# One stream of projection pieces across attention's chunks, the rotation's sum on another engine, and first loads in another order

## The chip, the cores and the metric

The kernel runs on the 8 cores of one Trainium2 chip. Each core computes one of the 8 batch rows, and the cores exchange nothing. The metric is the device time in microseconds (us) of the slowest core.

## What is computed

A macaron layer on x of 8 x 4096 x 1024: half a feed-forward layer with experts, attention, and half a feed-forward layer again, each on the layer-normed x.

```python
x = x + 0.5 * _L0_ffn_ref(_layernorm(x, axis=-1), L0_ffn_gate_w, L0_ffn_w1, L0_ffn_w2)
x = x + _L0_attn_ref(_layernorm(x, axis=-1), L0_attn_wq, ...)
x = x + 0.5 * _L0_ffn_ref(_layernorm(x, axis=-1), L0_ffn_gate_w, L0_ffn_w1, L0_ffn_w2)
```

In the FFN each of 8 experts picks the 1024 tokens (of 4096) with the highest gate probability, computes gelu(xin @ w1) @ w2 (1024 to 4096 to 1024), weights the result and adds it to its tokens. Attention is causal with 16 heads of 64; queries and keys are rotated by position.

## The kernel before, in words

Three stages follow one another in one program: FFN a, attention, FFN b. The two FFNs are the same code (emit_ffn); names begin with a_, c_ and b_ in the profile.

**FFN, the front.** 32 tiles of 128 rows are loaded by SP (L257), normalised on DVE (L311, which counts _xn up), written to xn_sp in DRAM by SP (L260, L263), transposed on PE and multiplied by the gate. In FFN a SP then copies x to x_res, eight transfers of 512 rows, 2 MB each (L266; their semaphore is _ini). DVE searches each expert's threshold and makes its list. POOL (GpSimd) starts six w1 loads when _xn has reached 24, eight w2 loads when it has reached 32, and then gathers the rows of expert 0 (L471), eight indirect transfers. PE transposes the gathered tiles (L529) and begins.

**FFN, an expert.** PE computes 32 column blocks of the hidden layer (L549, L550; 16 matmuls each; _hp counts blocks; ACT applies gelu, L585), then two halves of eight output groups (L569, 32 matmuls each), which DVE scales (L635) and POOL adds to DRAM by an indirect transfer (scatter, L483). A w1 load (L461) holds two blocks, and six buffers take turns. A half's w2 (L464) is eight loads, one half in each of two buffers; all eight must have landed before the half begins. All these loads read f32 and write bf16, 512 KB each. POOL issues loads, gathers and scatters in one order that is written out by hand: the loop over m (ten loads of w1, five of w2's second half, each after two more blocks), then the loop over halves and j. The first scatter of FFN a waits for _ini.

**Attention.** 8 chunks of 512 queries; in a chunk 8 pairs of heads; for a pair 4 (c + 1) steps, each one block of 128 keys. In a step PE makes the scores (L1071), ACT the exponentials (L965), POOL masks the four diagonal blocks (L872), and two steps later PE adds the weighted sum of v (weigh, L1090). The first weigh of a pair waits for DVE, which must have copied the pair before out of the two banks (take, L1254). Into the steps a stream of pieces is spread: fill(c) projects the 512 rows of chunk c + 1 (q, k, v; 240 pieces, each one matmul of 512 columns or half a transposition) and multiplies out chunk c - 1 (72 pieces, 9 for each of eight half tiles). Every engine runs the same stream and keeps to the same count: fill_due(c, t) says how many pieces are to be done after step t of chunk c. The stream ends with a chunk; what is left is done there. Before the next chunk, SP stores the new keys and values to DRAM and loads all keys of the next pair (load_kv); the first scores of a chunk wait for that.

```python
pieces = (240 if c < 7 else 0) + (72 if c >= 1 else 0)
start = 3 * steps // 8 if c == 7 else 0
length = steps - start - (4 if c == 0 else 10)
return max(0, min(pieces, (t + 1 - start) * pieces // length))
```

So the last 4 steps (10 from chunk 1 on) carry no piece. Below, stream c is the one that runs in chunk c; fill(-1) runs ahead of chunk 0.

The rotation of a projected half tile (rotate, L1169 to L1173) makes two products on DVE, t1 and t2; POOL adds them (L860, counted by _rp), and PE transposes the sum (turn_qk). In front of a pair's last step DVE also has the division (share, L1265, and invert, L1258), and between rotations the statistics of a tile two further on (ln_stats, ln_root: some 15 instructions on single columns).

Of the kernel before, what the change touches and what calls it, by code (L numbers as in the profile page):

```python
# [83 lines left out]
def pair_steps(c):  # L84
    return 4 * (c + 1)
# [15 lines left out]

def fill_due(c, t):


    steps = 8 * pair_steps(c)
    pieces = (240 if c < 7 else 0) + (72 if c >= 1 else 0)
    start = 3 * steps // 8 if c == 7 else 0
    length = steps - start - (4 if c == 0 else 10)
    return max(0, min(pieces, (t + 1 - start) * pieces // length))


def fill_end(c):

    return next(t for t in range(8 * pair_steps(c)) if fill_due(c, t) == (312 if c >= 1 else 240))


def build_program():
# [55 lines left out]
    def emit_ffn(t, run, S, src, target, copy_in, fence):  # L173
# [78 lines left out]
        def _(sync):  # L252
# [206 lines left out]
        def _(gp):  # L459
# [182 lines left out]
    def emit_attn(t, fence, weights_free):  # L642
# [56 lines left out]
        def _(sync):  # L699
# [140 lines left out]
        def _(gp_):  # L840
# [5 lines left out]
            def fill(c):  # L846
                ca, co = c + 1, c - 1
# [3 lines left out]
                for j in range(4):  # L851
                    if ca < 8:
                        i = 4 * ca + j
                        for m in range(2):
                            for half in range(2):
                                for _p in range(8):
                                    yield
                                r = 4 * i + 2 * m + half
# [500 lines left out]
```

## Time and profile before

| what | us |
|---|---|
| median of 3 runs (6457.64, 6013.1, 6343.39) | 6343.39 |
| profiled execution | 5954.63 |
| its span on the slowest core (core 0) | 5953.1 |
| spans of the eight cores | 5911.1 to 5953.1 |
| FFN a, from start to attention's first scores and projections | 0 to about 2100 |
| attention | about 2100 to 3910 |
| FFN b | about 3910 to 5953 |
| mean granted clock of TensorE on core 0 | 0.961 |

The profile is one execution, and its rows are of core 0. Times in the trace are counted from the span's start. A granted clock of 1.0 is 2.4 GHz, 0.5 is 1.2 GHz. Engines: PE is TensorE, DVE VectorE, ACT ScalarE, POOL GpSimd, SP SyncE. PE's matmuls overlap, so that one of 379 ns begins 216 ns after the one before.

### The profile page before, as it was taken

The page shows a single profiled execution, that of the slowest core. Times are in us where ns is not written, and L with a number is a line of the kernel's source. Part 1 is how long each engine was busy: PE and PEld are TensorE (multiplying, and loading weights), DVE is VectorE, ACT ScalarE, POOL GpSimd, SP SyncE. Part 2 cuts the span into 40 slices and gives each one's busy share as a digit, 9 for nine tenths or more (in the row PEclk, how much of TensorE's full clock was granted, in tenths as well). Part 3 has the DMA queues.
Part 4 walks back from the last instruction along what each step waited for, and adds up shares of the span by engine and source line. Part 5 has one row for each costly group of instructions (what it writes and reads, how often), then busy time and mean ns, then how long its engine had stood idle before and what let it go on. Part 6 is the DMA issues. An engine that isn't in the chain of part 4 may idle for free.

```text
span 5953.1 us, 72532 instructions; the slowest of 8 cores (5911.1 to 5953.1 us)
## 1 busy us (share of the span) xinstructions
PE 5290.5 (89%) x26187; PEld 2307.5 (39%) x26666; DVE 1171.8 (20%) x2465; ACT 1861.3 (31%) x1990; POOL 1120.8 (19%) x1301
## 2 busy tenths in 40 slices
PE   2199999999899977889999999953999999999999
PEld 2144444444444432233333332221444444444444
DVE  5200100101000055444333221154001001001000
ACT  2021121121121123445667778931211211211210
POOL 0012212212222122211111110001122222122121
PEclk9999999999999988999999999965999999999999
DMA  8858768758957423443332323254576576576572
GB/s 209 144 96 121 90 99 115 94 98 114 140 99 114 107 70 73 95 106 83 96 103 74 104 79 99 88 175 106 96 121 89 99 124 89 96 127 85 98 115 36
DMA packets 300966, 619.95 MB, mean 104 GB/s; under 512 B 135372, under 2 KB 137808, under 8 KB 297552
## 3 DMA queue, kind: packets, MB, share of 16 engines
q0 software_dynamic: 123360, 377.97, 41.1%
q1 hardware_dynamic: 177264, 237.31, 14.9%
q8 instruction: 228, 3.74, 0.3%
q14 instruction: 114, 0.93, 0.1%
HBM read 774.33 MB, written 143.00 MB: 154 GB/s over the span
## 4 chain that ended last, share of the span: by engine, by line
PE 82%; DVE 5%; DMA 4%; issue 3%; DVEq 2%; another core or an unknown queue 2%; ACT 1%; POOL 0%; SPq 0%; ACTq 0%; POOLq 0%
PE b_y L569 15%; PE a_y L569 15%; PE c_o L1090 8%; PE a_h L550 8%; PE b_h L550 8%; PE a_h L549 7%; PE b_h L549 7%; PE c_s L1071 5%; PE c_ax L990 5%; PE c_ax L1017 1%; PE c_ax L994 1%; ACT c_P L965 1%; DMA c_kb<-kT_d 1%; DMA kT_d<-c_kst 1%
## 5 line engine op out<-in xcount | busy, mean ns | idle before, releaser
L965 ACT ACTIVATE c_P<-c_s 128x1024 bf16<-128x1024 f32 (+3 forms) x1152 | 1071.1, 961 | 579.1 <-PE c_s L1071 564.6
L569 PE MATMUL a_y<-a_w2sb,a_hsb 128*128 128x512 bf16 x4002 | 888.8, 380 | 21.8 <-DVE a_ysb L635 16.7
L569 PE MATMUL b_y<-b_w2sb,b_hsb 128*128 128x512 bf16 x4002 | 886.1, 379 | 5.0
L550 PE MATMUL a_h<-a_xinT,a_w1sb 128*128 128x512 bf16 x2048 | 776.9, 379 | 6.0 <-ACT a_xinT L577 1.7
L550 PE MATMUL b_h<-b_xinT,b_w1sb 128*128 128x512 bf16 x2048 | 776.1, 379 | 6.1 <-ACT b_xinT L577 1.8
L1090 PE MATMUL c_o<-c_P,c_vb 128*65 128x512 bf16 (+3 forms) x2304 | 699.2, 383 | 82.7 <-DVE c_oU L1254 56.4
L549 PE MATMUL a_h<-a_xinT,a_w1sb 128*128 128x512 bf16 x1967 | 746.2, 379 | 0.0
L549 PE MATMUL b_h<-b_xinT,b_w1sb 128*128 128x512 bf16 x1967 | 745.4, 379 | 0.0
L585 ACT ACTIVATE a_hsb<-a_h 128x1024 bf16<-128x1024 f32 x256 | 262.1, 1024 | 1065.8 <-PE a_h L550 1065.8
L585 ACT ACTIVATE b_hsb<-b_h 128x1024 bf16<-128x1024 f32 x256 | 262.1, 1024 | 1064.4 <-PE b_h L550 1064.4
L569 PEld LDWEIGHTS a_y<-a_w2sb,a_hsb 128*128 128x128 bf16 x4096 | 399.1, 98 | 489.0 <-issue 20.6
L569 PEld LDWEIGHTS b_y<-b_w2sb,b_hsb 128*128 128x128 bf16 x4096 | 398.4, 98 | 470.1
L1071 PE MATMUL c_s<-c_QT,c_kb 64*128 64x512 bf16 (+3 forms) x2304 | 438.5, 376 | 71.8 <-DMA c_kb<-kT_d 56.5
L635 DVE TENSOR_SCALAR a_ysb<-a_y,a_g 128x512 f32<-128x512 f32 x128 | 96.0, 750 | 1497.6 <-PE a_y L569 1464.3
L635 DVE TENSOR_SCALAR b_ysb<-b_y,b_g 128x512 f32<-128x512 f32 x128 | 96.1, 750 | 1478.0 <-PE b_y L569 1478.0
L483 POOL DMA_INDIRECT x_res<-a_ysb,a_idx x128 | 209.3, 1635 | 928.0 <-DVE a_ysb L635 610.4
L483 POOL DMA_INDIRECT out<-b_ysb,b_idx x128 | 209.0, 1632 | 910.6 <-DVE b_ysb L635 591.8
L1071 PEld LDWEIGHTS c_s<-c_QT,c_kb 64*128 64x128 bf16 x2304 | 115.2, 93 | 508.5 <-issue 501.8
L1090 PEld LDWEIGHTS c_o<-c_P,c_vb 128*65 128x65 bf16 x2304 | 168.5, 111 | 349.7 <-issue 343.6
L549 PEld LDWEIGHTS a_h<-a_xinT,a_w1sb 128*128 128x128 bf16 x2048 | 200.5, 98 | 241.8 <-issue 2.6
L549 PEld LDWEIGHTS b_h<-b_xinT,b_w1sb 128*128 128x128 bf16 x2048 | 200.3, 98 | 241.7 <-issue 1.8
L550 PEld LDWEIGHTS a_h<-a_xinT,a_w1sb 128*128 128x128 bf16 x2048 | 200.5, 98 | 240.6 <-issue 0.8
(274 smaller groups left out, 3743.6 us busy)
## 6 DMA issues: line engine op xcount, KB each, us to landing
a_w1sb<-w POOLq DMA_DIRECT2D x128, 512.0 KB, 6.9
a_w2sb<-w POOLq DMA_DIRECT2D x128, 512.0 KB, 8.5
b_w1sb<-w POOLq DMA_DIRECT2D x128, 512.0 KB, 6.8
b_w2sb<-w POOLq DMA_DIRECT2D x128, 512.0 KB, 8.1
a_xb<-x SPq DMA_DIRECT2D x32, 512.0 KB, 5.8
c_xb<-x_res SPq DMA_DIRECT2D x32, 512.0 KB, 5.6
c_x1r<-x_res SPq DMA_DIRECT2D x64, 256.0 KB, 3.9
c_bcr<-rl_d SPq DMA_DIRECT2D x64, 256.0 KB, 4.1
```

Of the source, the lines that this page charges most:

```text
L483: gp.indirect_dma_start(out=target.rearrange("s (h c) -> (s h) c", h=2), out_offset=IndirectOffsetOnAxis(ap=idx2[e % 2][:, 2 * j + half:2 ...
L549: tn.matmul(h_ps[fc % 2].ap()[:, 0:512], lhs, xinT[:, dc * 1024:dc * 1024 + 512], start=(dc == 0), stop=(dc == 7))
L550: inst = tn.matmul(h_ps[fc % 2].ap()[:, 512:1024], lhs, xinT[:, dc * 1024 + 512:(dc + 1) * 1024], start=(dc == 0), stop=(dc == 7))
L569: inst = tn.matmul(y_ps[j % 2].ap()[:], hsb[:, fc * 1024 + j * 128:fc * 1024 + (j + 1) * 128], w2sb[half][:, fc * 512:(fc + 1) * 512], sta ...
L585: s.activation(out=hsb[:, fc * 1024:(fc + 1) * 1024], in_=h_ps[fc % 2].ap()[:], func=AF.Gelu).then_inc(S["_gel"], 1)
L635: v.tensor_scalar(out=ysb[n % 4][:], in0=y_ps[j % 2].ap()[:], scalar1=gts[e % 2][:, j:j + 1], scalar2=None, op0=ALU.mult).then_inc(S["_yev ...
L965: s.activation(out=P[g % NP][:].rearrange("p (h q) -> p h q", h=2)[:, :, q0:512], in_=s_ps[g % 2].ap().rearrange("p (h q) -> p h q", h=2)[ ...
L990: tn.matmul(axf(u), xnT[i % 2][:, dc * 128:(dc + 1) * 128], w_sb[m][:, dc * D + half * 512:dc * D + half * 512 + 512], start=(dc == 0), st ...
L994: tn.matmul(axf(u), csb["sel4"][:, r * 128:(r + 1) * 128], brow[:, half * 512:(half + 1) * 512], start=False, stop=True).then_inc(S["_axD" ...
L1017: tn.matmul(axf(u), OT[co % 2][:, p * 512 + j * 128:p * 512 + (j + 1) * 128], w_sb["wo"][:, p * D + half * 512:p * D + half * 512 + 512], ...
L1071: inst = tn.matmul(s_ps[g % 2].ap()[:, h * 512 + q0:(h + 1) * 512], kbuf[gp % 2][64 * h:64 * h + 64, kb * 128:(kb + 1) * 128], QT[c % 2][6 ...
L1090: inst = tn.matmul(o_ps[h].ap()[0:65, q0:512], vbuf[gp % 2][:, kb * 130 + 65 * h:kb * 130 + 65 * h + 65], P[g % NP][:, h * 512 + q0:(h + 1 ...
```

## The change

It has four parts.

1. **Pieces run on over chunk ends.** One stream is chained over all chunks. fill_due counts over the whole kernel: 24 pieces are done before the first step of chunk 0 (PE only), at the end of chunks 0 to 5 the stream is 40 pieces into the next chunk's, and chunks 6 and 7 end ten steps early as before. load_kv for the next chunk is placed by keys_ready, the step after which the chunk's own pieces are through; SP counts one piece further than the others.
2. **The rotation's sum.** POOL makes it in fill(-1) and fill(0) alone. From stream 1 on DVE makes it, right behind the two products (96 sums for 24 tiles), and DVE no longer waits for POOL there, save once.
3. **Pieces ahead of a pair's first weighted sum.** At step 2 of a pair PE does the step's pieces first and the weigh of step 0 after them.
4. **First transfers spread.** In both FFNs the six w1 loads wait for all 32 tiles, and w2 of expert 0 is loaded inside expert 0's loops: its first half and two loads of its second behind the ten w1 loads, six more behind the scatters j = 0 to 5. In FFN a the last four copies of x wait for blocks 6, 12, 18 and 24 of expert 0.

```diff
+def sums_on_gpsimd(c):
+    return c <= 0
+PIECES = [240, 312, 312, 312, 312, 312, 310, 72]
+AHEAD = [40, 40, 40, 40, 40, 40, 0, 0]
+AHEAD_FIRST = 24
 def fill_due(c, t):
     steps = 8 * pair_steps(c)
...
+    first = sum(PIECES[:c]) + (AHEAD[c - 1] if c >= 1 else AHEAD_FIRST)
+    last = sum(PIECES[:c + 1]) + AHEAD[c]
+    begin = 3 * steps // 8 if c == 7 else 0
+    length = steps - begin - (10 if c >= 6 else 0)
+    return first + max(0, min(last - first, (t + 1 - begin) * (last - first) // length))
+def keys_ready(c):
+    return next(t for t in range(8 * pair_steps(c)) if fill_due(c, t) >= sum(PIECES[:c + 1]))
...
                 for k in range(8):
+                    if k >= 4:
+                        sync.wait_ge(S["_hp"], at["_hp"] + 6 * (k - 3))
                     sync.dma_start(out=target[k * 512:(k + 1) * 512, :], in_=src[k * 512:(k + 1) * 512, :]).then_inc(S["_ini"], 16)
...
-            gp.wait_ge(S["_xn"], at["_xn"] + 24)
+            gp.wait_ge(S["_xn"], at["_xn"] + NT)
             for n in range(6):
                 load_w1(n)
-            gp.wait_ge(S["_xn"], at["_xn"] + NT)
-            for k in range(8):
-                load_w2(0, 0, k)
...
                     load_w1(16 * e + m + 6)
-                    if m % 2 == 1:
+                    if e == 0:
+                        load_w2(m // 8, 0, m % 8)
+                    elif m % 2 == 1:
                         load_w2(1, e, m // 2)
...
-                load_w2(1, e, 5)
+                if e >= 1:
+                    load_w2(1, e, 5)
...
                         scatter(e, half, j)
-                        if half == 0 and j < 2:
+                        if half == 0 and e == 0 and j < 6:
+                            load_w2(1, 0, 2 + j)
+                        elif half == 0 and e >= 1 and j < 2:
                             load_w2(1, e, 6 + j)
-                        elif half == 0 and e + 1 < E:
+                        if half == 0 and j >= 2 and e + 1 < E:
                             load_w1(16 * (e + 1) + j - 2)
...
-                        due = fill_due(c, p * pair_steps(c) + k)
+                        due = fill_due(c, p * pair_steps(c) + k) + 1
                         for done in range(done + 1, due + 1):
                             next(stream, None)
-                        if p == 7 and c < 7 and k == max(2, fill_end(c) - 7 * pair_steps(c)):
-                            for _x in stream:
-                                pass
+                        if p == 7 and c < 7 and k == max(2, keys_ready(c) - 7 * pair_steps(c)):
                             load_kv(gp + 1)
...
+            stream, done = chain.from_iterable(fill(c) for c in range(8)), 0
+            for done in range(1, AHEAD_FIRST + 1):
+                next(stream)
             for c in range(8):
-                stream, done = fill(c), 0
...
                         scores(gp, k)
-                        if k >= 2:
+                        if k > 2:
                             weigh(gp, k - 2)
-                        elif gp >= 1:
+                        elif k < 2 and gp >= 1:
                             weigh(gp - 1, pair_steps((gp - 1) // 8) - 2 + k)
                         due = fill_due(c, p * pair_steps(c) + k)
                         for done in range(done + 1, due + 1):
                             next(stream, None)
-                for _x in stream:
-                    pass
+                        if k == 2:
+                            weigh(gp, 0)
...
-                if r >= 2:
+                if sums_on_gpsimd(c) and r >= 2:
                     v.wait_ge(S["_rp"], r - 1)
+                elif not sums_on_gpsimd(c) and r == 32:
+                    v.wait_ge(S["_rp"], 32)
...
                 v.drain().then_inc(S["_rt"], 1)
+                if not sums_on_gpsimd(c):
+                    v.tensor_tensor(out=qkb[m][i % 2][:, half * 512:(half + 1) * 512], in0=t1[r % 2][:], in1=t2[r % 2][:],
+                                    op=ALU.add).then_inc(S["_rp"], 1)
```

## Rows read from the trace of the kernel before

**Rows 1.** Busy time, share of the span and instructions of PE (the page).

```profile
PE 5290.5 (89%) x26187; PEld 2307.5 (39%) x26666; DVE 1171.8 (20%) x2465; ACT 1861.3 (31%) x1990; POOL 1120.8 (19%) x1301
```

**Rows 2.** Chain of waits, front of FFN a: start us, us, what.

```profile
87.73 0.81 DVE a_xn L311
90.80 0.81 DVE a_xn L311
...
106.73 18.24 DMA a_xb<-x
...
130.54 0.81 DVE a_xn L311
...
198.40 72.70 another core or an unknown queue
```

**Rows 3.** Waits, whole span: engine line waited for: us, times, longest.

```profile
PE a_tr L529 <- DMA a_xin<-xn_sp,a_idx: 72.8, 1, 72.8
```

**Rows 4.** DMA queues from 140 to 250 us: packets, MB, share of 16 engines.

```profile
q1 hardware_dynamic: 368, 15.73, 77.7%
q0 software_dynamic: 541, 1.99, 17.6%
```

**Rows 5.** Instructions that write x_res before 300 us: the copies, issue and landing.

```profile
L266 SPq DMA_DIRECT2D x_res<-x x8: 585/801/2293, 133.1 to 139.9; - x8
...
DMA to landing us min/median/max: 18.4/64.5/107.3
```

**Rows 6.** DMA queues from 283 to 410 us (hidden layer of expert 0, FFN a).

```profile
q0 software_dynamic: 3070, 10.74, 46.7%
```

**Rows 7.** Waits of PE: whole span (three), to 2317.3 us, and from 3365.3 to 3648.

```profile
PE c_s L1071 <- DMA c_kb<-kT_d: 56.5, 8, 10.1
PE c_o L1090 <- DVE c_oU L1254: 56.4, 76, 4.8
PE c_o L1090 <- POOL c_P L872: 25.1, 20, 2.9
...
PE c_s L1071 <- DMA c_kb<-kT_d: 17.6, 2, 10.1
...
PE c_s L1071 <- DMA c_kb<-kT_d: 3.0, 1, 3.0
```

**Rows 8.** Windows: stretch, us, busy PE, PEld, DVE, ACT, POOL, clock, DMA, GB/s.

```profile
2654.00:2664.00 10.00, 3.89 (x11) 1.21 (x13) 0.12 (x1) 1.84 (x2) 0.54 (x2) 0.50 0.49 106
2715.00:2729.00 14.00, 11.24 (x37) 3.77 (x38) 4.25 (x9) 3.46 (x4) 1.98 (x3) 0.52 0.45 133
```

**Rows 9.** Timeline: last gather issue of each FFN's expert 0, PE's start behind b's.

```profile
211.31 0.95 POOL L471 DMA_INDIRECT a_xin<-xn_sp,a_idx  x1 [0.30 <-issue]
...
4128.57 0.95 POOL L471 DMA_INDIRECT b_xin<-xn_sp,b_idx  x1 [0.30 <-issue]
...
4132.87 0.59 PE L529 MATMUL b_tr<-s_ident,b_xin 128*128 128x128 bf16 x4 [17.19 <-DMA b_xin<-xn_sp,b_idx]
```

**Rows 10.** Timeline of ACT in expert 0: two successive blocks.

```profile
290.79 1.02 ACT L585 ACTIVATE a_hsb<-a_h 128x1024 bf16<-128x1024 f32 x1 [2.43 <-PE a_h L550]
294.24 1.02 ACT L585 ACTIVATE a_hsb<-a_h 128x1024 bf16<-128x1024 f32 x1 [2.43 <-PE a_h L550]
```

**Rows 11.** DMA issues (the page): count, KB each, median us to landing.

```profile
a_w2sb<-w POOLq DMA_DIRECT2D x128, 512.0 KB, 8.5
```

**Rows 12.** Timeline at a pair start of chunk 3: PE, and DVE ahead of it.

```profile
2716.93 1.20 PE L1090 MATMUL c_o<-c_P,c_vb 128*65 128x512 bf16 x2 [3.84 <-DVE c_oU L1254]
...
2716.00 0.20 DVE L1258 RECIPROCAL c_Rr<-c_R 128x8 f32<-128x8 f32 x1 [0.16 <-issue]
2716.12 1.26 DVE L1254 COPY c_oU<-c_o 65x512 f32<-65x512 f32 x2
```

**Rows 13.** Groups by line and shape: busy us, mean ns, idle before, releaser.

```profile
L1265 DVE TENSOR_TENSOR c_OT<-c_oU,c_bcr 64x512 bf16<-64x512 f32 x128 | 97.8, 764 | 40.5 <-DMA c_bcr<-rl_d 27.4 <-issue 10.7
L1169 DVE TENSOR_TENSOR c_t<-c_ax,c_cos 128x512 f32<-128x512 f32 x115 | 79.5, 691 | 328.7 <-PE c_ax L994 321.4 <-issue 4.5 <-POOL c_rotq L860 2.5
...
L1208 DVE TENSOR_TENSOR c_x2s<-c_x1r,c_ax 128x512 f32<-128x512 f32 x64 | 43.9, 686 | 313.6 <-PE c_ax L1020 291.2 <-DMA c_x1r<-x_res 22.4
```

**Rows 14.** Window of chunk 2: columns as in rows 8.

```profile
2482.00:2665.00 183.00, 156.50 (x753) 56.35 (x766) 82.83 (x177) 87.33 (x96) 33.74 (x48) 0.93 0.39 93
```

More of the change, by code:

```diff
@@ L2 @@
 from contextlib import ExitStack
-from itertools import count
+from itertools import chain, count
 import concourse.bass as bass
@@ L99, in copies_on_scalar @@
     return c <= 1
+def sums_on_gpsimd(c):
[3 more added lines that the diff above has]
+AHEAD_FIRST = 24
 def fill_due(c, t):
     steps = 8 * pair_steps(c)
[L106 to L114, printed above, removed]
+    first = sum(PIECES[:c]) + (AHEAD[c - 1] if c >= 1 else AHEAD_FIRST)
[5 more added lines that the diff above has]
+    return next(t for t in range(8 * pair_steps(c)) if fill_due(c, t) >= sum(PIECES[:c + 1]))
 def build_program():
@@ L828, in _ @@
                             shares_out(gp - 1)
-                for _x in stream:
-                    pass
+            for _x in stream:
+                pass
             shares_back(62)
@@ L851, in fill @@
                 for j in range(4):
[L852 to L858, printed above, removed]
-                                gp_.wait_ge(S["_rt"], r + 1)
-                                gp_.tensor_tensor(out=qkb[m][i % 2][:, half * 512:(half + 1) * 512], in0=t1[r % 2][:], in1=t2[r % 2][:],
-                                                  op=ALU.add).then_inc(S["_rp"], 1)
+                    i = 4 * (c + 1) + j
+                    for m in range(2):
+                        for half in range(2):
+                            for _p in range(8):
                                 yield
-                        for _p in range(18 + (2 if i + 1 < NT else 0) + (4 if j >= 1 else 0)):
+                            r = 4 * i + 2 * m + half
+                            gp_.wait_ge(S["_rt"], r + 1)
+                            gp_.tensor_tensor(out=qkb[m][i % 2][:, half * 512:(half + 1) * 512], in0=t1[r % 2][:], in1=t2[r % 2][:],
+                                              op=ALU.add).then_inc(S["_rp"], 1)
                             yield
-                    if co >= 0 and j >= 2:
-                        for _p in range(36):
-                            yield
+                    for _p in range(20 + (4 if j >= 1 else 0)):
+                        yield
+                for _p in range(4):
+                    yield
             def mask(g, k):
@@ L876, in _ @@
                 pass
+            stream, done = chain.from_iterable(fill(c) for c in range(8) if sums_on_gpsimd(c)), 0
             for c in range(8):
-                stream, done = fill(c), 0
                 for p in range(8):
@@ L888, in _ @@
                             mask(g, 3)
-                for _x in stream:
-                    pass
         block.gpsimd(_)
@@ L954, in _ @@
                 pass
+            stream, done = chain.from_iterable(fill(c) for c in range(8) if copies_on_scalar(c)), 0
             for c in range(8):
-                stream, done = fill(c), 0
                 for p in range(8):
@@ L967, in _ @@
                                      func=AF.Exp, scale=0.125).then_inc(S["_ex"], 1)
-                        if copies_on_scalar(c):
-                            due = fill_due(c, p * pair_steps(c) + k)
-                            for done in range(done + 1, due + 1):
-                                next(stream, None)
-                if copies_on_scalar(c):
-                    for _x in stream:
-                        pass
+                        due = fill_due(c, p * pair_steps(c) + k)
+                        for done in range(done + 1, due + 1):
+                            next(stream, None)
         block.scalar(_)
@@ L1095, in _ @@
                 pass
+            stream, done = chain.from_iterable(fill(c) for c in range(8)), 0
+            for done in range(1, AHEAD_FIRST + 1):
+                next(stream)
             for c in range(8):
-                stream, done = fill(c), 0
                 for p in range(8):
@@ L1108, in _ @@
                             next(stream, None)
-                for _x in stream:
-                    pass
+                        if k == 2:
+                            weigh(gp, 0)
+            for _x in stream:
+                pass
             weigh(63, 30)
@@ L1151, in ln_apply, with rotate @@
                                     op0=ALU.subtract, op1=ALU.mult).then_inc(S["_xn"], 1)
-            def rotate(u, i, m, half):
+            def rotate(c, u, i, m, half):
                 ca, j = i // 4, i % 4
@@ L1225, in fill @@
                                 if m < 2:
-                                    rotate(u, i, m, half)
+                                    rotate(c, u, i, m, half)
                                 elif not copies_on_scalar(c):
@@ L1278, in _ @@
                 pass
+            stream, done = chain.from_iterable(fill(c) for c in range(8)), 0
             for c in range(8):
-                stream, done = fill(c), 0
                 for p in range(8):
@@ L1294, in _ @@
                                 invert(gp - 1)
-                for _x in stream:
-                    pass
+            for _x in stream:
+                pass
             take(63)
```

2 lines of the change are left out of this document (1 added, 1 removed).

## The prediction

> **What bounds the kernel now.** I read the page first: PE is busy for 89% of the span [rows 1], and in the two FFN stages it runs without a gap. So time is to be had only where PE stands still or runs at the lower of its two clocks. The chain of waits shows the first such place, the front of FFN a. The tiles of the normalisation come 3.07 us apart (87.73, 90.80) until w1 loads go out beside them; the tile that would have been due seven steps later, at 112.3, comes at 130.54, which is 18.2 us late, and the reader sees a row's load on the chain for 18.24 us [rows 2]. Then the chain lies for 72.70 us on a queue that it can't name [rows 2]. The waits say what it was: PE's first transposition waited 72.8 us for the gathered rows of expert 0 [rows 3].
>
> Why a gather takes so long is in the DMA queues of that stretch. From 140 to 250 us SP's queue (q1, the copies of x to x_res) moved 15.73 MB and POOL's queue (q0, w2 loads and the gather) only 1.99 MB [rows 4]: 18 GB/s for POOL while copies are in flight. The copies landed one after another: issued from 133.1 to 139.9, landed 18.4 to 107.3 us after that, so (107.3 - 18.4 + 6.8) / 7 = 13.7 us for each 2 MB [rows 5]. Without copies POOL's queue had 10.74 MB in 46.7% of 127 us, so 181 GB/s when busy [rows 6].
>
> In attention the waits of PE name three releasers: the keys at stream ends, 56.5 us in eight waits, the DVE copy of a finished pair's sums, 56.4 us in 76, and POOL's mask, 25.1 us in 20 [rows 7]. Behind such a wait the clock falls: 0.50 in the ten microseconds around the end of stream 2 [rows 8], that is 1.2 GHz.
>
> **The change, part by part.** The sum is made against the profiled execution, 5954.6 us (span 5953.1 and 1.5 around it).
>
> *Front of FFN a, gain 72.* The w1 loads now wait for all 32 tiles, so the 18.2 us are gone and everything to the last issue of the gather moves from 211.31 [rows 9] to 193.1. The w2 loads no longer stand ahead of the gather, and only four copies do. From about 113 on these take 4 x 13.7 = 55 us, to 168; the six w1 loads (3.1 MB) get 55 x 0.018 = 1.0 MB meanwhile, and the remaining 2.1 MB need 12 us at 181 GB/s, to 180. So POOL's queue is empty before 193. In FFN b, where it was empty, PE began 4.3 us after the last issue (4128.57, 4132.87) [rows 9]; here that gives 197.4 against 271.1, a gain of 73.7, and I take 72. Bounds: 46, if the four copies take as long as six, and 74.
>
> *Hidden layer of expert 0 in FFN a, loss 16.* What was removed from the front comes back here. Two column blocks take 2 x 3.45 = 6.9 us [rows 10]; for each pair POOL now issues a w1 and a w2 load, 1.05 MB, where it issued one and a half on average, and SP starts a copy after blocks 6, 12, 18 and 24, every 20.7 us. SP's new wait holds up nothing: behind it are only copies and, much later, attention's weights. In 20.7 us POOL's queue is asked for 3.15 MB and gets 13.7 x 0.018 + 7.0 x 0.181 = 1.5 MB. Before the first copy two pairs are through (2.1 MB at 20.7 us), then 3.6 at 41.4, 5.1 at 62.1, 6.6 at 82.8. A w1 load is wanted ten blocks after it is asked for. The sixth (5.8 MB into the queue) is wanted at 75.9 and comes about 2 us late; the seventh (6.8 MB) is wanted at 85 and has the whole fourth copy ahead of it, 14 us. Sum 16. Then the queue catches up (181 GB/s against 152 asked). Bounds: 0 and 4 x 13.7 = 55.
> The Trainium skill states the rule behind this (DMA: Bandwidth & Descriptors, section Queues, rings and completion order): each DMA engine serves its queues in turn, one whole packet at a time. The trace agrees, since 368 packets of q1 moved eight times as much as 541 of q0 [rows 4]. If packets were alike, the rule would give POOL half of the engines, and the loss would be 0.
>
> *Second half of w2 for expert 0, loss 3 in both FFNs.* Six of its eight loads now follow scatters; the last goes out after the sixth of eight output groups, so at least 2 x 32 x 3.45 / 16 = 13.8 us ahead of its use, and a w2 load lands in 8.5 us [rows 11]. With w1 loads and scatters in the same queue it may come late: bounds 0 and 17 (twice 8.5), I take 3.
>
> *Front of FFN b, gain 11.* The same wait for all tiles, without copies. Bounds 0 and 18.2; the pattern is the same, at the lower clock. The gather there was not held up.
>
> *Stream ends, gain 46.* The pieces of the next stream now run through a stream's end, and the keys of the next chunk are written 5 (stream 0) to 25 steps before it. Of the 56.5 us the last wait, 3.0, stays (stream 6 still ends ten steps early) [rows 7]. The first, 10.1, is filled by 24 pieces: 24 x 0.216 = 5.2. The second is 17.6 - 10.1 = 7.5 [rows 7]; its load goes out two steps ahead of the end, so I take 4.5. The five others, 35.9, go. Bounds 0 and 53.5. The wait is not only moved: PE has the same 2182 pieces to do, and those that fill the gap are missing elsewhere, where PE was full.
> *The clock behind them, gain 13.* In the stretch around an end PE did 3.89 us of work at 0.50 [rows 8]; at full clock that is 1.9. Seven ends, 13. Bounds 0 and 27.
>
> *Pieces ahead of a pair's first weighted sum, and the sums on DVE: gain 10.* At step 2 a pair's first weighted sum waits until DVE has emptied the previous pair's banks. The pieces of that step, 8 in stream 0 down to 0.5 in stream 7, now go first: 1.7 to 0.1 us of cover, 41 us over 64 pairs if each waited that long; many wait less, so I take 20. Against it: the long waits come from DVE being late. The reader sees one of 3.84 us; DVE begins the two copies at 2716.12, having only just finished a tile's statistics and a pair's division [rows 12]. From stream 1 on DVE also makes 96 sums. The nearest rows are 686 ns (same shape, one operand in PSUM) and 764 ns (half the partitions, both operands in SBUF) [rows 13]; I take 0.70, so 67 us of DVE. There are two sums to each of the 48 pair starts; if in a third of these one lies ahead of the copies, that is 16 x 0.7 = 11. Net 9 to 10. Bounds -15 and 41.
> *Masks, gain 15.* POOL's masks stood behind sums that waited for DVE. In 48 of 64 pairs that goes. Bounds 0 and 25.1 [rows 7]. The clock there: 11.24 us of work at 0.52 behind one long gap [rows 8]; I take 6 for a few gaps that become short, bounds 0 and 20.
> *DVE elsewhere, loss 5.* In stream 2 DVE was busy 82.8 of 183 us [rows 14], 45%, and it waited 321 us for pieces before rotations [rows 13]; a sum stands after the bank is given free. Bounds 0 and 20.
>
> Sum: 72 - 16 - 3 + 11 + 46 + 13 + 10 + 15 + 6 - 5 = 149. **5954.6 - 149 = 5805.6, so 5806 us.** The list of runs has a median of 6343.39 (6.5% above the profiled execution) and a lowest of 6013.1 (1.0% above); the forecast is for an execution like the profiled one, a ratio of 0.975.
>
> **The rivals.**
> *DVE becomes the late engine (slower).* Place: the copies of a pair's sums at its successor's second step. If a sum and its wait push them behind, a pair start costs what the long one cost, 3.84 us in place of the mean 56.4 / 64 = 0.9, and 11.24 x 0.48 = 5.4 for the clock [rows 8, 12]: 8.3 in all. The gains other than those of pair starts and masks are 118; 15 such pairs of 48 use them up, 29 make it slower by over 2%. With 30: 5954.6 - 118 + 249 = 6086. For it: the sums go in ahead of the copies. Against it: DVE's idle share [rows 13, 14].
> *The copies starve the w1 loads at every block.* 55 in place of 16: 5845. For it: the queues' shares [rows 4]. Against it: six buffers, and 7 us free of copies in each round.
> *The keys come late all the same,* since SP's load waits for stores that wait for DVE: the 46 and the 13 stay, 5865. Against it: at least 8 steps from stream 1 on, at 1.9 us each.
> *Pair starts get better than I count:* 41 + 25 + 20 in place of 31: 5751.
>
> **How the numbers follow.** Forecast 0.60 (between 5770 and 5840), better pair starts 0.13, starved loads 0.12, late keys 0.10, DVE late 0.05. The measurement tells about 2% from no change, so 119 us, 5835. Faster by more: 0.56 of the forecast's 0.60, the 0.13, and 0.03 of the starved loads, 0.72. Slower: 0.04 of the 0.05. The rest, 0.24, within 2%. The range runs from 5715 (better pair starts, no loss at the w1 loads and both upper bounds of the stream ends: 149 + 55 + 16 + 7.5 + 14 = 241) to 5905 (starved loads and late keys together): two in ten lie outside.
>
> **What would show it right or wrong.** Right: PE's wait for the first gathered rows falls from 72.8 to under 10 us, and the first hidden layer begins near 209; a w1 wait of some 15 us appears in expert 0 of FFN a and nowhere in b; the waits for keys fall from 56.5 to about 11; POOL's masks release PE for under 10 us. Wrong: the wait for gathered rows stays over 30, PE waits for DVE's copies over 70 us, or the granted clock between 2100 and 3600 doesn't rise.

## The result, and the profile after

The changed kernel's profiled execution took 5766.7 us (span 5765.1, core 1), 188 less than the 5954.6 of the kernel before, where 149 were forecast. The first comparison gave a ratio of 0.9595 [0.9568, 0.9623], a later one in more executions 0.9678 [0.9650, 0.9706] (last experiment), against a forecast of 0.975. The medians of all executions (6178 before, 6164 after) hold disturbed ones, in which the cores of one die ran slower; they are left out everywhere below, and of the experiment on the front only cores 0 to 3 are used for that reason.

Where the 188 came from, by marks in the two traces (first or last instruction of a stage, median of the eight cores, us):

| Stretch | before | after | gain | forecast |
|---|---|---|---|---|
| FFN a to the first hidden matmul | 281.0 | 208.9 | 72.1 | 72 |
| its hidden layer, expert 0 | 113.3 | 134.7 | -21.4 | -16 |
| its output, expert 0 | 114.0 | 114.6 | -0.6 | -3 |
| its other experts | 1589.0 | 1592.1 | -3.1 | 0 |
| attention, first projection to end of stream 7 | 1769.3 | 1649.2 | 120.1 | 85 |
| FFN b to the end of its normalisation | 150.9 | 138.1 | 12.8 | 11 |
| the rest (passage into attention, FFN b behind its normalisation) | 1919.1 | 1917.7 | 1.4 | 0 |

Everything outside attention came within 6 us of its forecast. Attention gave 35 more. The gains sum to 181; the slowest core, which sets the time, gained 188.

The page's first two parts, for PE and its clock:

```profile
PE 5293.2 (92%) x26666; PEld 2301.0 (40%) x26666; DVE 1225.1 (21%) x2561; ACT 1864.3 (32%) x1990; POOL 999.6 (17%) x1205
...
PE   2689999999899988899999999936999999999999
...
PEclk9999999999999999999999999957999999999999
```

PE's busy time hardly moved (5290.5 in [rows 1]), the span did: 89% became 92%. DVE has 96 instructions more and POOL 96 fewer: the sums.

The chain of waits at the front of FFN a (start, us, what), which answers to [rows 2]:

```profile
87.92 0.70 DVE a_bst L309
89.98 0.81 DVE a_xn L324
93.04 0.81 DVE a_xn L324
...
111.42 0.81 DVE a_xn L324
114.84 0.81 DVE a_xn L324
115.93 1.01 PE a_tr L446 x8
```

The tiles stay 3.07 us apart up to the last (3.42), and no row's load stands on the chain.

The waits of PE over the whole span (engine and line, waited for: us, times, longest), which answer to [rows 3] and [rows 7]:

```profile
PE c_ax L994 <- DVE c_t L1182: 30.6, 16, 4.3
...
PE c_o L1094 <- DVE c_oU L1267: 24.4, 52, 4.0
PE a_h L564 <- DMA a_w1sb<-w: 17.8, 2, 9.7
PE a_tr L544 <- DMA a_xin<-xn_sp,a_idx: 16.6, 1, 16.6
PE b_tr L544 <- DMA b_xin<-xn_sp,b_idx: 16.4, 1, 16.4
...
PE c_s L1075 <- DMA c_kb<-kT_d: 14.0, 4, 6.1
...
PE c_o L1094 <- POOL c_P L882: 2.0, 3, 0.7
```

The gathered rows of FFN a now come as they do in FFN b (16.6 and 16.4). In attention the keys fell from 56.5 to 14.0, the copies of a pair's sums from 56.4 to 24.4, the masks from 25.1 to 2.0. One wait grew: that for rotated tiles, from 19.8 to 30.6. In it PE stands before a projection until DVE gives free the bank that a rotation reads: L1182 is the last of the rotation's products, and the sum (L1185) comes behind it. A w1 wait of 17.8 is new, in expert 0 of FFN a alone.

The copies of x, by the instructions that write x_res, answering to [rows 5]:

```profile
L279 SPq DMA_DIRECT2D x_res<-x x8: 488/528/2401, 117.4 to 307.2; - x8
...
DMA to landing us min/median/max: 17.1/19.4/57.1
```

The fourth landed 57.1 us after its issue and the first 18.7, with 1.9 us from the first issue to the fourth, so (57.1 - 18.7 + 1.9) / 3 = 13.4 us each; the later four took 17.1 to 19.8 each, beside POOL's loads.

Windows of chunks 4 and 5 (columns as in rows 8), core 0, after:

```profile
2758.00:2967.00 209.00, 206.13 (x1026) 71.40 (x1025) 91.48 (x192) 153.18 (x161) 13.54 (x32) 1.00 0.37 104
2967.00:3203.00 236.00, 233.53 (x1152) 79.80 (x1151) 90.87 (x192) 185.47 (x194) 13.55 (x32) 1.00 0.36 101
```

Chunk 4 of the kernel before:

```profile
2868.00:3096.00 228.00, 212.70 (x1002) 72.90 (x1018) 82.71 (x176) 149.99 (x158) 34.32 (x48) 0.95 0.34 89
```

In chunks 4 and 5 PE is now busy for 99% at a clock of 1.00; before, it was 93% at 0.95. On all eight cores the granted clock does not fall in these two chunks. DVE took on 8.8 us of sums in chunk 4 and is still idle for over half.

### The profile page after: what moved, and what is told of

Read it like the earlier page. It is cut to its first block, busy times and chain, and to the rows that moved or that the text cites. A ratio compares the mean times of both kernels' runs of the same rounds, so it can differ in the third digit from the quotient of the medians.

```text
span 5765.1 us, 72822 instructions; the slowest of 8 cores (5745.2 to 5765.1 us)
## 1 busy us (share of the span) xinstructions
PE 5293.2 (92%) x26666; PEld 2301.0 (40%) x26666; DVE 1225.1 (21%) x2561; ACT 1864.3 (32%) x1990; POOL 999.6 (17%) x1205
## 4 chain that ended last, share of the span: by engine, by line
PE 84%; DVE 5%; DMA 3%; DVEq 3%; issue 2%; ACT 1%; another core or an unknown queue 1%; POOL 0%; SPq 0%; ACTq 0%; POOLq 0%
PE b_y L584 15%; PE a_y L584 15%; PE c_o L1094 9%; PE b_h L564 8%; PE b_h L565 8%; PE a_h L564 7%; PE a_h L565 7%; PE c_s L1075 5%; PE c_ax L994 4%; PE c_ax L1021 2%; PE c_ax L998 1%; DMA a_w1sb<-w 1%; DVE c_t L1179 1%; DVEq L311 1%
## 5 line engine op out<-in xcount | busy, mean ns | idle before, releaser
L584 PE MATMUL a_y<-a_w2sb,a_hsb 128*128 128x512 bf16 x4096 | 895.0, 379 | 17.9 <-DVE a_ysb L650 16.3
L564 PE MATMUL a_h<-a_xinT,a_w1sb 128*128 128x512 bf16 x2048 | 779.3, 381 | 19.2 <-DMA a_w1sb<-w 17.8
L565 PE MATMUL a_h<-a_xinT,a_w1sb 128*128 128x512 bf16 x2048 | 779.0, 380 | 0.0
L564 PE MATMUL b_h<-b_xinT,b_w1sb 128*128 128x512 bf16 x2048 | 777.0, 379 | 1.7 <-ACT b_xinT L592 1.4
L565 PE MATMUL b_h<-b_xinT,b_w1sb 128*128 128x512 bf16 x2048 | 776.9, 379 | 0.0
L1094 PE MATMUL c_o<-c_P,c_vb 128*65 128x512 bf16 (+3 forms) x2304 | 687.6, 378 | 27.7 <-DVE c_oU L1267 24.4
L496 POOL DMA_INDIRECT out<-b_ysb,b_idx x128 | 208.9, 1632 | 911.6 <-DVE b_ysb L650 583.9
L882 POOL TENSOR_SCALAR_AFFINE_SELECT c_P<-c_P 128x256 bf16<-128x256 bf16 x256 | 114.3, 447 | 1376.7 <-ACT c_P L973 1376.1
L564 PEld LDWEIGHTS b_h<-b_xinT,b_w1sb 128*128 128x128 bf16 x2048 | 200.5, 98 | 243.3 <-issue 3.9
L565 PEld LDWEIGHTS b_h<-b_xinT,b_w1sb 128*128 128x128 bf16 x2048 | 200.5, 98 | 240.0 <-issue 0.8
```

Source lines behind the costliest of these rows:

```text
L496: gp.indirect_dma_start(out=target.rearrange("s (h c) -> (s h) c", h=2), out_offset=IndirectOffsetOnAxis(ap=idx2[e % 2][:, 2 * j + half:2 ...
L564: tn.matmul(h_ps[fc % 2].ap()[:, 0:512], lhs, xinT[:, dc * 1024:dc * 1024 + 512], start=(dc == 0), stop=(dc == 7))
L565: inst = tn.matmul(h_ps[fc % 2].ap()[:, 512:1024], lhs, xinT[:, dc * 1024 + 512:(dc + 1) * 1024], start=(dc == 0), stop=(dc == 7))
L584: inst = tn.matmul(y_ps[j % 2].ap()[:], hsb[:, fc * 1024 + j * 128:fc * 1024 + (j + 1) * 128], w2sb[half][:, fc * 512:(fc + 1) * 512], sta ...
L882: gp_.affine_select(out=band, in_=band, pattern=[[0, 2], [1, 128]], base=0, channel_multiplier=-1, compare_op=ALU.is_ge, fill=zero).then_i ...
L1094: inst = tn.matmul(o_ps[h].ap()[0:65, q0:512], vbuf[gp % 2][:, kb * 130 + 65 * h:kb * 130 + 65 * h + 65], P[g % NP][:, h * 512 + q0:(h + 1 ...
```

## The experiments

Attention's length is read as three terms: PE's work at full clock, its idle time, and half of its busy time at the lower granted clock (1.2 GHz in place of 2.4, so half of that time is lost). The last two are added up from PE's instructions and the clock records, and the first is what is left of the length. As a median of the cores it came out between 1524.7 and 1527.9 us in eleven traces, so the other two account for every difference. The three edits of attention are called E (pieces past chunk ends), O (pieces ahead of the first weighted sum) and S (sums on DVE). The table holds all eight combinations, medians of the cores, us; its last four columns are PE's waits. The length is taken between slightly other marks than above (1771.5 for 1769.3). Each row is one execution: run once more, the kernel before had a length of 1776 with 56 of keys, and the changed kernel 1649 (1647 to 1657 in the runs on the front, which leave attention alone), so a difference of 5 to 10 us is no more than executions differ by.

| Edits | length | idle | half of low-clock work | keys | copies of sums | masks | rotated tiles |
|---|---|---|---|---|---|---|---|
| none (before) | 1771.5 | 177.5 | 66.8 | 52.8 | 56.7 | 26.0 | 21.6 |
| O | 1762.0 | 172.3 | 63.0 | 62.1 | 31.7 | 21.9 | 33.8 |
| S | 1765.2 | 173.9 | 64.6 | 56.1 | 66.5 | 3.5 | 27.8 |
| O, S | 1753.1 | 171.0 | 55.1 | 74.9 | 31.3 | under 3 | 42.9 |
| E | 1701.1 | 122.3 | 51.0 | 13.8 | 40.3 | 34.2 | 17.1 |
| E, O | 1678.1 | 103.8 | 50.0 | 14.2 | 20.3 | 35.2 | 17.9 |
| E, S | 1670.7 | 112.0 | 36.7 | 15.7 | 46.5 | under 4 | 27.8 |
| E, O, S (after) | 1649.7 | 88.7 | 36.0 | 13.4 | 24.4 | 1.5 | 32.1 |

**One edit undone each.** O undone (row E, S):

```diff
-                        if k > 2:
+                        if k >= 2:
                             weigh(gp, k - 2)
...
-                        if k == 2:
-                            weigh(gp, 0)
```

> The changed kernel with one edit undone: at step 2 of a pair the first weighted sum goes ahead of the pieces again. The profiled execution of the changed kernel is 5766.7 us, PE's waits for DVE's copies of a pair's sums are 24.4 us in it, and a core's streams 1 to 7 hold about 53 us at the lower clock. Theory A (the pieces cover the wait, each undone edit brings back its own waits and the clock behind them): these waits grow by 15 to 20 us and some 10 us come back through the clock, about 5793 us. Theory B (the order does nothing once sums and masks have left POOL, since DVE is no longer late): waits under 30 us, 5767 to 5775 us. Theory C (the three edits of attention help each other, and the clock falls again at every pair): over 35 us, 5802 us or more.

Measured 5797.1 us, attention 21.0 longer. The waits of PE for the copies (slowest core):

```profile
PE c_o L1094 <- DVE c_oU L1265: 47.4, 92, 5.9
```

22 us of waits came back and almost nothing through the clock (36.7 against 36.0): theory A in its waits, not in its 10 us of clock.

S undone (row E, O): the sums go back to POOL in all streams, with the steps in its own order that the out-projection needs there.

```diff
 def sums_on_gpsimd(c):
-    return c <= 0
+    return c <= 6
...
```

> The changed kernel with one edit undone: the rotation's sums are made by POOL in all streams, ahead of and between its masks, as before. Theory A (masks queue behind sums): PE's waits for POOL's mask grow from 2 us to 15 to 25 us, and with the clock 25 to 35 us are lost, about 5797 us. Theory B (the sums cost DVE more than they cost POOL): waits for DVE's copies of a pair's sums fall under 24 us, and the time falls by 5 to 15 us, about 5757 us. Theory C (the edits help each other): lost more than 45 us, 5812 us or more.

Measured 5812.8 us, attention 28.4 longer. PE's waits (slowest core):

```profile
PE c_o L1097 <- POOL c_P L885: 36.0, 23, 2.9
...
PE c_o L1097 <- DVE c_oU L1270: 20.5, 45, 3.5
...
PE c_ax L997 <- DVE c_t L1185: 18.4, 14, 3.8
```

By attention this is theory A, with masks above its 15 to 25. The time is 46 longer, which is theory C's size; but 24 of that fall ahead of attention and behind it (core 3, against core 1 of the changed kernel), where nothing was changed, and the median core lost 37. The sums on DVE do cost something, 4 us at the copies and 14 at the rotated tiles; they are worth it, half through idle time (15.1) and half through the clock (14.0).

E undone (row O, S):

```diff
-AHEAD = [40, 40, 40, 40, 40, 40, 0, 0]
-AHEAD_FIRST = 24
+AHEAD = [0, 0, 0, 0, 0, 0, 0, 0]
+AHEAD_FIRST = 0
...
-    length = steps - begin - (10 if c >= 6 else 0)
+    length = steps - begin - (10 if c >= 1 else 4)
```

> The changed kernel with one edit undone: no pieces run on past a chunk's end, and the pieces of a chunk end 10 steps ahead of its end (4 in chunk 0), as before. Theory A: PE's waits for the keys grow from 14 us to about 56 us, and with the clock behind them 60 us are lost, about 5827 us. Theory B (where the pieces fall against the pair starts matters as well, since a rotation that falls on a pair start holds up DVE's copies): the waits for DVE's copies grow too, by 10 us or more, and 75 us or more are lost, 5842 us or more. Theory C (the waits move only: what PE does in the ends it lacks elsewhere): under 35 us, at most 5800 us.

Measured 5886.1 us, attention 103.4 longer. That is theory B's size (75 or more) without its mark: the waits for the copies grew by 7 us, not by 10. The waits (slowest core):

```profile
PE c_s L1075 <- DMA c_kb<-kT_d: 77.0, 9, 11.9
...
PE c_ax L994 <- DVE c_t L1182: 37.1, 19, 5.7
...
PE c_o L1094 <- DVE c_oU L1267: 31.3, 49, 4.2
```

The keys did not go back to the 56.5 of the kernel before, they went to 77.0 (72 to 80 on six cores, 52 and 54 on two). The three edits undone singly cost 21.0 + 28.4 + 103.4 = 152.8, where together they brought 121.8. So they do not add up, and the next runs put them on one at a time.

**One edit alone.** E alone is the changed kernel with O and S undone, O alone the kernel before with that one edit.

> The changed kernel with two edits of attention undone together, the order at step 2 and the sums (on POOL in all streams again), so that of the attention's edits only the pieces past chunk ends are left. Undone singly the three cost attention 21.8 us (order), 30.4 (sums) and 107 (chunk ends), 159 in all, where before and after differ by only 120. Theory A (the shares overlap in the chunk ends, whose edit holds most of the gain by itself): attention is 1649 + 52 = 1701 us, about 5819 us in all, so the chunk ends alone are worth 68. Theory B (order and sums hurt each other's cover: a late mask and a late copy meet in one gap): attention under 1690 us, under 5808. Theory C (each needs the other): over 1715 us, over 5833.

Attention took 1701.1 us, theory A. The median core ended at 5817; core 3 ended 34 us later in this execution (17 of it before attention), so the time is 5852.8. E alone is worth 70.4.

> The kernel before with one edit alone: the pieces of step 2 go ahead of a pair's first weighted sum. Attention takes 1769 us in the kernel before, 5954.6 us in all in its profiled execution. Theory A (the order is worth what undoing it cost): 22 us faster, 1747 us, about 5933 us. Theory B (with sums on POOL and lulls at each end it is worth less, since DVE is late by more than the pieces cover): 5 to 12 us. Theory C (nothing): within 4 us.

Measured 5951.9 us, attention 9.5 shorter: theory B by its size. PE's waits (slowest core):

```profile
PE c_s L1071 <- DMA c_kb<-kT_d: 58.4, 8, 10.9
PE c_o L1090 <- DVE c_oU L1256: 31.8, 45, 3.6
PE c_ax L990 <- DVE c_t L1174: 30.4, 19, 5.1
```

Theory B's reason was not borne out: the edit does all that it does elsewhere, 25 us off the copies' waits. In the table 9 us come back as keys and 12 as rotated tiles.

S alone is the kernel before with the sums of streams 1 to 6 moved to DVE.

> The kernel before with one edit alone: the rotation's sums of streams 1 to 6 on DVE, the rest as it was (pieces end 10 steps ahead of a chunk's end, old order at step 2). As medians over the cores attention takes 1771.5 us in the kernel before, and PE waits there 26.0 us for POOL's masks, 52.8 for keys and 21.6 for rotated tiles. Theory A (while chunk ends are lulls, what is saved at pair starts comes back as a wait for keys and rotated tiles): mask waits under 4 us, keys and rotated tiles together 74 to 95 us or more, attention 1757 to 1768 us. Theory B (the edits add up: worth the 28 us that undoing it cost in the changed kernel): attention about 1743 us. Theory C (DVE becomes late without the order at step 2): waits for DVE's copies of a pair's sums over 75 us in place of 56.7, attention longer than 1771.

Measured 5943.5 us, attention 6.3 shorter by the medians of its length: theory A by the total. Its place was partly another: of 22.5 us of masks, 10 came back at the copies, 6 at the tiles and 3 at the keys, the last no more than a repeat differs by.

```profile
PE c_o L1095 <- DVE c_oU L1264: 66.7, 83, 5.9
PE c_s L1076 <- DMA c_kb<-kT_d: 58.5, 9, 10.1
PE c_ax L995 <- DVE c_t L1179: 25.3, 18, 3.6
...
PE c_o L1095 <- POOL c_P L877: 3.4, 5, 1.4
```

Alone the three bring 70.4 + 9.5 + 6.3 = 86.2, almost the 85 of the forecast; the other 36, well clear of what executions differ by, appear only when they stand together. Of pairs, E and S bring 100.8 (24 over their sum), E and O 93.4 (13 over), O and S 18.4 (3 over).

What the keys took back without E can be followed in the traces. The end of chunk 3 on core 1, from PE's last transposition of the new keys over their store and load to the scores that wait for them, in the kernel before:

```profile
2848.09 0.61 PE L1003 MATMUL c_ax<-s_ident,c_rotk 128*128 128x128 bf16 x8
2849.50 2.68 SPq L727 DMA_DIRECT2D kT_d<-c_kst  x2
2856.97 0.33 SPq L782 DMA_DIRECT2D c_kb<-kT_d  x1
2864.24 0.61 PE L1071 MATMUL c_s<-c_QT,c_kb 64*128 64x512 bf16 x2 [6.54 <-DMA c_kb<-kT_d]
```

and in the one with O and S and no E:

```profile
2813.76 0.61 PE L1007 MATMUL c_ax<-s_ident,c_rotk 128*128 128x128 bf16 x8
2815.70 3.46 SPq L742 DMA_DIRECT2D kT_d<-c_kst  x2
2825.31 0.33 SPq L797 DMA_DIRECT2D c_kb<-kT_d  x1
2832.83 0.61 PE L1075 MATMUL c_s<-c_QT,c_kb 64*128 64x512 bf16 x2 [9.46 <-DMA c_kb<-kT_d]
```

PE comes to the wait 9.0 us after the transposition in both. What grew is mostly the time from the stores' issue to that of the load, which waits for their landing: from 7.5 to 9.6 us. Over seven ends (medians of the cores) PE's own way to the wait is 62.3 us in the kernel before, with O alone and with S alone, and 61.4 with O and S; from the copy of the last keys to their landing it is 90.5, 99.5, 95.4 and 110.7 (93.9 in the kernel before run once more). So PE does not come to the keys earlier; they land later. Why is open; the kernel with O and S also keeps the changed kernel's order of SP's stores and loads, which O alone has not. With all three edits PE has 146.9 us of work in that place, which covers it.

**The front.** All of the front's edits undone, the loads in the hidden layer of expert 0 too:

```diff
-            gp.wait_ge(S["_xn"], at["_xn"] + NT)
+            gp.wait_ge(S["_xn"], at["_xn"] + 24)
             for n in range(6):
                 load_w1(n)
+            gp.wait_ge(S["_xn"], at["_xn"] + NT)
+            for k in range(8):
+                load_w2(0, 0, k)
...
-                    if k >= 4:
-                        sync.wait_ge(S["_hp"], at["_hp"] + 6 * (k - 3))
...
```

> The changed kernel with the front of the FFN undone: w1 loads after 24 tiles, all eight first w2 loads ahead of the gather, all eight copies of x at once. By the marks of the two profiles (front 72 gained in FFN a and 13 in FFN b, 21 lost in the hidden layer of expert 0) 64 us are lost, about 5831 us, and attention does not change (1649 us from its first projection to the end of the last stream, within 5). The rival, that a phase between the cores or a clock carried over from the front is part of attention's gain, would show as an attention that is 10 us longer or more.

On cores 0 to 3 the first hidden layer began at 285.0 us, took 113.6, and FFN b's normalisation took 154.0; the spans are 5824 to 5839 us. Attention took 1654.7 us, 5.0 longer than 1649.7, so the front and attention are separate gains.

Only the waits between the copies taken away:

> The changed kernel without SP's waits between the last four copies of x: all eight go out at once, and the gather still has no w2 loads ahead of it. Theory A (copies hold up whatever POOL loads beside them, by 13.7 us each): the first hidden layer begins 20 to 40 us later than the changed kernel's 208.9 us, and its 134.7 us fall to about 113, so the two cancel within 15 us: about 5772 us. Theory B (it is the w2 loads between the w1 loads that hold up the hidden layer): its 134.7 us stay, and the whole is 20 us slower or more, 5787 us.

```diff
-                    if k >= 4:
-                        sync.wait_ge(S["_hp"], at["_hp"] + 6 * (k - 3))
```

Measured 5809.8 us. The hidden layer's stage fell to 113.3, as theory A said, but it began at 261.5, 52.6 later and not 20 to 40; the two do not cancel, 31 us are lost.

```profile
PE a_tr L542 <- DMA a_xin<-xn_sp,a_idx: 69.0, 1, 69.0
```

So of the front's 72 us only 19.5 come from the other two edits (all tiles first, no w2 ahead of the gather), and 52.6 from holding four copies back. The w2 loads between the w1 loads cost nothing by themselves.

The same bytes in shorter rows:

```diff
-                    sync.dma_start(out=target[k * 512:(k + 1) * 512, :], in_=src[k * 512:(k + 1) * 512, :])
+                    for r in range(2):
+                        sync.dma_start(out=target[k * 512:(k + 1) * 512, r * 512:(r + 1) * 512],
+                                       in_=src[k * 512:(k + 1) * 512, r * 512:(r + 1) * 512])
...
```

> The changed kernel with each copy of x made as two transfers of half rows, so with rows of 2 KB in place of one stretch of 2 MB; the bytes are the same. Theory A (a copy takes the engines from POOL's loads because its packets are long): POOL's queue gets a larger share beside the copies, the w1 waits of 17.8 us in the first hidden layer fall under 6, that stage falls from 134.7 to under 121 us, and the gathered rows come as soon or sooner: about 5752 us. Theory B (it is the bytes: the engines are full, whoever is served): the stage stays within 4 us of 134.7, about 5767 us. Theory C (short rows cost the copies more time): the copies take over 20 us each in place of 13.7, and the stage grows.

Measured 5797.5 us on the slowest core; the first hidden layer began at 217.3 and took 135.5. PE's waits up to 360 us (slowest core), and the queues from 115 to 176 us (core 3; packets, MB, share of 16 engines):

```profile
PE a_tr L546 <- DMA a_xin<-xn_sp,a_idx: 36.9, 2, 24.3
...
PE a_h L566 <- DMA a_w1sb<-w: 2.5, 2, 1.7
```

```profile
q1 hardware_dynamic: 3424, 6.77, 57.1%
q0 software_dynamic: 864, 3.15, 38.9%
```

The changed kernel in the same stretch and core:

```profile
q1 hardware_dynamic: 481, 8.91, 77.7%
q0 software_dynamic: 251, 0.96, 15.9%
```

The packets did what theory A said of them: SP's fell from 18.5 KB to 2.0 KB in the mean, POOL's queue moved 3.15 MB in place of 0.96 beside them, and the w1 waits of 17.8 us fell to 2.5 (4 to 6 on most other cores). That agrees with the rule of the Trainium skill that the prediction cites (DMA: Bandwidth & Descriptors, section Queues, rings and completion order), by which an engine changes queues only between whole packets. The time did not follow. Both queues together moved 9.9 MB in these 61 us in either kernel, so what POOL gained the copies lost: the first four took until 203.9 us, 88 from their first issue, where the changed kernel's took 59 (core 1), which is theory C's mark. The gathered rows waited 24.3 in place of 16.5, and the rows of expert 1, at the end of the stage, 12.6 more. The stage stayed as theory B said, but the whole is 31 us slower (19 by the median core), a size that none of them gave.

One copy more ahead of the gather:

```diff
-                    if k >= 4:
-                        sync.wait_ge(S["_hp"], at["_hp"] + 6 * (k - 3))
+                    if k >= 5:
+                        sync.wait_ge(S["_hp"], at["_hp"] + 6 * (k - 4))
```

> The changed kernel with one copy more ahead of the gather: five copies of x go out at once and three wait for hidden blocks 6, 12 and 18. In the changed kernel the DMA engines stand still for some 15 us ahead of the gathered rows, and a copy takes 13.7 us. Theory A (bytes: the hidden layer lacks 2 us per MB, and the front has room for one copy more): the first hidden layer begins within 5 us of 208.9, its stage falls from 134.7 to 121 to 129 us, the whole is 3 to 12 us faster than the changed kernel, about 5760 us. Theory B (the fifth copy meets the w1 loads and the gather): the hidden layer begins 10 to 14 us later and the stage falls by as much, no change. Theory C: one late w1 load per copy: the stage falls by 4 times 1, since three copies remain, 5 us.

Theory B: the hidden layer began at 220.1 (11.2 later) and took 123.5 (11.2 less); its end is at 343.6 us against 343.7, and the profiled execution took 5766.5. PE's waits up to 360 us:

```profile
PE a_tr L544 <- DMA a_xin<-xn_sp,a_idx: 28.4, 1, 28.4
...
PE a_h L564 <- DMA a_w1sb<-w: 7.7, 1, 7.7
```

DMA from 115 to 344 us (core 0): the engines' busy tenths in 40 slices of 5.7 us and the packets, first the changed kernel's, then this one's:

```profile
DMA  8999996698999710009599599929997999929993
DMA packets 5568, 35.00 MB, mean 153 GB/s; under 512 B 822, under 2 KB 822, under 8 KB 5302
```

```profile
DMA  9999956999929998000177998999799299999980
DMA packets 5562, 35.00 MB, mean 153 GB/s; under 512 B 816, under 2 KB 816, under 8 KB 5296
```

The two kernels moved the same 35.00 MB in the same 229 us. A copy moved ahead of the gather only chose who waits. But the engines were not busy throughout: in both kernels they stand still for three slices, 17 us. This lull lies behind the landing of the gathered rows (201 to 218 us in the changed kernel) and not ahead of it, where the expectation had put it: the next w1 load goes out at 217.4 and the next copy at 231.2. A copy sent into the lull was not tried, nor fewer bytes, so what bounds the end of the stage is not shown. No kernel of these runs beats the changed one.

**The times themselves.** The kernel before's first timed runs (6010.0 and 6013.1) lay 1% above its profiled one.

> The kernel before once more, nothing changed: its profiled execution took 5954.6 us, other undisturbed ones 5978.1, 6010.0 and 6013.1, where the changed kernel's lie within 5766.7 to 5770.9. Theory A (the waits at pair starts and chunk ends fall out otherwise in each execution, and the slowest of eight cores sets the time): the spans of the cores differ by 10 to 40 us from core to core in one execution, and the times from 5950 to 6015. Theory B (the profiled execution was one of its own, timed ones are 1% longer as a rule): all cores of the timed ones lie above 5990, and core to core they differ as little as the changed kernel's, by 20 us.

17 executions lay between 5955.0 and 5990.8, median 5966.6; within one, the cores' spans differ by 24 to 67 us (5922.6 to 5989.2 in the slowest). Theory A, as far as to 5991, with the cores further apart than its 10 to 40.

> The changed kernel once more, nothing changed, timed in turn with the kernel before. The first comparison gave 0.9595 [0.9568, 0.9623], but from two undisturbed executions of the kernel before (6010.0 and 6013.1), where 17 later ones lie between 5955.0 and 5990.8 with a median of 5966.6. Theory A (those two were from the upper end of a spread that the kernel before has and the changed kernel has not): 5767 / 5967 = 0.967, between 0.964 and 0.969. Theory B (the two programs really stand 4% apart when timed in turn): 0.957 to 0.962.

0.9678 [0.9650, 0.9706]: theory A for the ratio. Its reason, a spread that the changed kernel has not, is not shown: in this comparison the changed kernel took 5763.3 to 5784.5 in four executions, the kernel before 5958.9 to 5970.5 in five. PE's wait for keys in the kernel before goes from 42.4 to 62.9 us over the cores of one execution, while its wait for copies stays within 56.0 to 58.3: of its waits that for keys varies most. Why the first two executions lay at 6010 and above stays open.

## Where the prediction was right, and the step that failed

*Front of FFN a, 72:* measured 72.1. The place was right (copies ahead of the gather; w2 loads out of the way). Its mark of under 10 us for the gathered rows was wrong: 16.6 remain, which is the latency that FFN b shows in [rows 9] as 17.19, and that the sum had in it.

*Hidden layer, 16:* measured 21.4. Some 17 of it are w1 waits. On core 3 they come at 288.6 us (79 after the layer's start, where the sixth load was due at 75.9) with 8.8 us, and at 320.7 with 8.2; the sum had 2 and 14, so that its total was right and its split was not. The other 4 to 7 are PE's work at a granted clock of 0.50 behind the two waits (on core 0 from 290.0 to 300.2 and from 320.7 to 330.9 us), a term that the sum had at nothing. The cause was confirmed by the copies sent at once.

*Second half of w2, 3; front of FFN b, 11:* 0.6 and 12.8.

*Stream ends, 46 of waits and 13 of clock:* E alone gave 55.2 of idle time (177.5 to 122.3) and 15.8 through the clock. Right, and 12 short: keys fell by 39.0, and 16 us of the copies' waits went as well, while the masks' grew by 8.

*Pieces and sums at pair starts, 10; masks, 15 and 6; DVE elsewhere, -5:* 26 in all; beside E they measured 51.4 (1701.1 to 1649.7). This is the step that failed, and the sums on DVE are the part of it that was mis-sized. The pieces were priced at 20 and measured 21.0 to 23.0 beside E. The sums were priced at 15 + 6 - 11 - 5 = 5 and measured 28.4 to 30.4:

- Masks: 15 were taken of the 25.1 that the kernel before shows. With E they are 34.2 to 35.2, and at least 30 of that went.
- The clock there: 6 were taken from one gap; 14 came back.
- The copies, held up by the sums: 11 were charged; the cost was 4 to 6.
- DVE elsewhere: 5 were charged; the rotated tiles cost 11 to 14 more.

Each wait was priced by its own row in the kernel before, and the price was used for a kernel in which E had changed the waits around it. In the kernel before the same two edits are worth 18.4 and not 26: of the 25 + 24 us taken from copies and masks, the keys took back 22 (52.8 to 74.9) and the rotated tiles 21 (21.6 to 42.9). The prediction asked this question for the pieces ("the wait is not only moved") and not for the pair starts. With E the keys take nothing back (13.8 to 13.4), the tiles 15. Why the keys land later without E, and why E lengthens the masks' wait, is open.

*DVE as the late engine* (the slower rival) has its mechanism: S alone lengthens the copies' waits by 10 us, with E by 6. That is far from its 8.3 us at each of 15 pair starts or more; DVE is idle for 46 to 72% of streams 1 to 6 (windows after, core 1).

In the sum: 149 forecast, 181 by the marks of the median core; attention is 35 above its forecast, all else 3 below. By the table, which has 121.8 for attention, the excess is 11 of E, 23 of the sums and 3 of the pieces. The measured 5766.7 lies 3 us under the band of the forecast (5770 to 5840) and 16 above the rival of better pair starts. That rival had 86 in place of 31, so 81 in place of 26 with DVE's loss; measured beside E, the two edits are 51.4, about halfway.

## What to carry to other kernels

What a removed wait is worth depends on the waits that are still there: the order and the sums brought 18.4 us with the chunk ends as before and 51.4 with them changed. So price the wait that can absorb the others first (here the chunk ends), then price the rest again with it gone, by the waits as they then are and with the clock behind each. And moving a transfer ahead of another may only choose who waits: the fifth copy cost the front 11.2 us and gave the hidden layer as much.

## What had not been expected

PE's full-clock work in attention is the same within 3.2 us in eleven traces, so its length is read off from idle time and half of the low-clock work. Without E, PE's own way to the keys at the chunk ends is the same within 1 us too (62.3 and 61.4), and that wait differs by how late the keys' store and load land. Copying x in rows that gave 2.0 KB packets in place of 18.5 KB let POOL's queue move 3.15 MB in place of 0.96 in the same 61 us, with 9.9 MB for both queues in either case, and the kernel was slower for it.
